# Gathers without a bound: a graph kernel's indirect DMAs drop the index comparison

## The chip, the cores and the metric

The kernel runs on one core of a Trainium2 chip. The metric is the device time of one execution in microseconds (us), lower is better. A profiled execution also gives a trace: every instruction of the engines PE (matrix products; PEld is its weight load), DVE (vector), ACT (scalar), POOL and SP, and the packets of the DMA queues. A change of less than 0.3% (about 13.5 us here) can't be told from none.

## The reference

A graph of 100000 nodes and 50000 edges, 64 features per node, passes through two graph convolutions and then three attention layers. Each layer reads rows of a table at the source of every edge (a gather) and sums what the edges bring into their destination. Cut to that:

```python
def _graph_conv(x, src, dst, out_norm_src, in_norm_dst, W, b):      # twice
    msg = (x * out_norm_src[:, None])[src]
    agg = jax.ops.segment_sum(msg, dst, num_segments=N_NODES)
    return (agg * in_norm_dst[:, None]) @ W + b
...
def _transformer_conv(x, src, dst, eattr, ...):                     # three times
    q, k, v, e = x @ Wq + bq, x @ Wk + bk, x @ Wv + bv, eattr @ We
    kj = k[src] + e
    alpha = jnp.sum(q[dst] * kj, axis=-1) / jnp.sqrt(jnp.float32(C))
    a = softmax of alpha over the edges of one dst
    out = jax.ops.segment_sum(a[..., None] * (v[src] + e), dst, num_segments=n)
    return out + x @ Ws + bs
...
x = _layernorm(x + two convolutions with relu)
x = _layernorm(x + three attention layers with prelu between them)
```

## The kernel before

The edges are sorted by destination and padded to 128 x 392: partition p holds 392 consecutive edges, and a chunk is 7 of these columns (T = 7), so that a pass over all edges has 56 chunks (CH). Node rows that have edges are computed edge by edge, and dense node rows apart from that, in the two convolutions.

The gathers are the work of POOL's queue. `gathers` (line 570) issues, for one chunk, seven indirect DMAs: each takes 128 indices, one per partition, from a column of an index tile and fetches 128 rows of 64 numbers (68 in the first convolution) from a table in memory. Six passes call it, in this order on POOL, 392 gathers each and 2352 in all:

- phase 0: rows of x at the destinations, into `x1b`. SP stores each chunk to `xd_rows`, and a chunk may be gathered again into the same buffer when that store has landed. SP loads the first dense rows (`xin`) only after the last of these stores. Meanwhile DVE, ACT and PE count the degrees of the nodes (line 1109 makes one-hot rows for it), and after that ACT stores the degrees into `ext`.
- two convolution passes, into `gs` from `ext` and from `tab_h1`; the chunk two before must have been read (`gc_msg`, DVE line 1404). DVE, ACT and PE compute the dense node rows of all attention layers beside them.
- three attention passes, into `gs` from `tab[l]`; PE must have transposed the chunk two before (`t_trg`, line 749 by `pair_transposes`). In the third of them POOL also issues seven scatters of finished rows per chunk (line 650, 392 in all).

After each pass POOL runs `fix`: one to three small gathers (line 584) and one small scatter (line 611), which mend the rows at the partitions' edges.

POOL takes its instructions in the order of the program, there is no planner. An indirect DMA with a bound gets that bound in a register, so the program has a register move ahead of every one of them; the move has the line of the call, and the semaphore that a chunk waits for is waited for at the move of its first gather. The bound itself is the table's last row (for example `NPAD - 1`), and an index above it would be skipped (`oob_is_err=False`). The indices of the gathers all lie inside their tables: padding edges point at rows of the padding.

Of the kernel before, what the change touches and what calls it, by code (L numbers as in the profile page):

```python
# [92 lines left out]
def gnn_kernel(nc, x, src, dst, eaT, W1, b1, W2, b2, layers, prelu_a, out):  # L93
    with ExitStack() as ctx:
# [3 lines left out]
        def sem(name):  # L98
            return ctx.enter_context(nc.semaphore(name))
# [161 lines left out]
        def ln_sems(name):  # L261
# [25 lines left out]
        ld = {k: [sem(f"{k}{b}") for b in range(2)] for k in  # L287
              "ld_hrow ld_ea ld_x1 ld_xin got gat scat st_xd st_agg st_hn st_hd st_t1 st_t2 st_od".split()}
# [250 lines left out]
        def _(pool):  # L539
# [30 lines left out]
            def gathers(phase, c, idx, table, bound, to, width):  # L570

                for t in range(T):
                    pool.indirect_dma_start(out=to(c % 2, t)[:, 0:width], out_offset=None, in_=table,  # L573
                                            in_offset=bass.IndirectOffsetOnAxis(ap=idx[:, c * T + t:c * T + t + 1], axis=0),
                                            bounds_check=bound, oob_is_err=False).then_inc(ld["got" if phase == 0 else "gat"][c % 2], 16)

            def opened(r):

# [38 lines left out]
            for c in range(CH):  # L617
                need(pool, ld["st_xd"][c % 2], 16 * (c // 2))
                gathers(0, c, stage_i[1], x, NPAD - 1, lambda b, t: x1b[b][:, t * D:(t + 1) * D], D)
# [3 lines left out]
            for r in range(2):  # L623
                opened(r)
                if r:
                    pool.wait_ge(S["idx_made"], 1)
                idx = stage_i[0] if r == 0 else gi[GI[r]]
                table, bound, width = (ext, NPAD - 1, XW) if r == 0 else (tab_h1, EPAD + P - 1, D)
                if r == 0:
                    pool.wait_ge(S["prepared"], 1)  # L630
                for c in range(CH):
                    need(pool, S["gc_msg"], r * CH + c - 1)
                    gathers(1 + r, c, idx, table, bound, lambda b, t: gs[b][:, t, :], width)
                fix(r)

            for l in range(3):
                r = 2 + l
                if l == 0:
                    for q in range(4):
                        pool.wait_ge(st_x1[q], 16 * 2 * QUADS)  # L640
                elif l == 1:
                    dense_done(pool)
                opened(r)
                idx = gi[GI[r]]

                def scatters(c):

                    pool.wait_ge(LS["LE"]["LE_out"], CH + c + 1)
                    for t in range(T):
                        pool.indirect_dma_start(out=out, out_offset=bass.IndirectOffsetOnAxis(ap=gi[3][:, c * T + t:c * T + t + 1], axis=0),  # L650
                                                in_=hnew[c % 2][:, t, :], in_offset=None, bounds_check=NPAD - 1,
                                                oob_is_err=False).then_inc(ld["scat"][c % 2], 16)

                for c in range(CH):
                    need(pool, S["t_trg"], l * CH + c - 1)
                    gathers(1 + r, c, idx, tab[l], NPAD + EPAD - 1, lambda b, t: gt[b][:, t * D:(t + 1) * D], D)
                    if l == 2 and c >= 2:
                        scatters(c - 2)
                if l == 2:
                    scatters(CH - 2)  # L660
                    scatters(CH - 1)
                fix(r)
# [1019 lines left out]
```

## Time and profile before

| what | us |
|---|---|
| three runs, median | 4509.52 |
| three runs, lowest to highest | 4506.82 to 4520.4 |
| the profiled execution | 4518.91 |
| its span, first to last instruction | 4516.8 |

The profiled execution lies 9.4 us (0.2%) above the median of the runs, and 2.1 us lie outside its span. Times in the trace count from the start of the span. A row of a group of instructions gives their number, their busy time and mean, and behind the bar the time that the engine idled right before them and what ended it; "issue" is idle time in which the engine waited for nothing that the profile shows.

### The profile page before, as it was taken

To read this page: it belongs to the slowest core of one execution; us is meant where nothing else is said; L and a number is where in the kernel's file an instruction comes from. 1 tells how busy PE (TensorE), PEld (TensorE's weight loads), DVE (VectorE), ACT (ScalarE), POOL (GpSimd) and SP (SyncE) were. 2 spreads that over 40 slices of the span, in tenths; PEclk is the share of its full clock that TensorE was granted. 3 is DMA by queue.
4 is the path that set the end of the run, shared out by engine and by line. 5 is a ranking of instruction groups with operands and counts; after the bars stand their busy time and mean duration, and the time that the engine had idled before them with its cause. 6 is when DMAs were issued, how large, how long until landed. Compare 5 with 4: busy or idle time off the path is not lost.

```text
span 4516.8 us, 70793 instructions
## 1 busy us (share of the span) xinstructions
PE 2821.3 (62%) x14011; PEld 2332.4 (52%) x14011; DVE 3251.8 (72%) x7557; ACT 2216.9 (49%) x7192; POOL 3106.7 (69%) x2791
## 2 busy tenths in 40 slices
PE   7991005888877888886667775777854444444442
PEld 2330004777766677675666664677744443444332
DVE  8996015888878999997778887788875555555554
ACT  6881004666556666664444442444424444444443
POOL 8885467666646555553777775777757777777774
PEclk9995556877776666666766655655555555555555
DMA  4449975555544554453444443444432222222221
GB/s 82 75 81 64 65 98 142 172 155 170 162 143 149 161 163 159 160 161 117 124 119 129 129 127 91 128 130 131 130 101 80 71 80 80 80 72 78 80 80 38
DMA packets 528078, 514.66 MB, mean 114 GB/s; under 512 B 276930, under 2 KB 419057, under 8 KB 527986
## 3 DMA queue, kind: packets, MB, share of 16 engines
q1 hardware_dynamic: 338738, 422.65, 30.5%
q0 software_dynamic: 88720, 89.48, 10.9%
q10 hardware_dynamic: 100528, 1.64, 4.4%
q14 instruction: 75, 0.61, 0.0%
q8 instruction: 17, 0.28, 0.0%
HBM read 218.37 MB, written 324.76 MB: 120 GB/s over the span
## 4 chain that ended last, share of the span: by engine, by line
POOL 24%; issue 24%; PE 10%; DVE 6%; DMA 3%; ACT 2%; POOLq 1%; DVEq 0%; ACTq 0%; SPq 0%
POOL gs L573 19%; POOL out L650 6%; PE ps L757 5%; PE ps L749 3%; DMA gs<-tab,gi 3%; ACT degrees_or_dense L845 1%; PE ps L754 1%; PE ps L741 1%; DVE msgF L1404 1%; POOLq L573 0%; DVE lne_sum L1062 0%; DVE degrees_or_dense L1066 0%; DVE nodes_or_dense L1081 0%; DVE aux_or_rows L1372 0%; ACT degrees_or_dense L839 0%
## 5 line engine op out<-in xcount | busy, mean ns | idle before, releaser
L573 POOL DMA_INDIRECT gs<-tab,gi x1176 | 1345.0, 1144 | 389.1 <-issue 362.2
L757 PEld LDWEIGHTS ps<-wpair,degrees_or_dense 128*128 128x128 f32 (+1 forms) x3584 | 690.9, 254 | 91.9 <-issue 45.9
L749 PE MATMUL ps<-ident,gs 128*128 128x128 f32 (+1 forms) x672 | 167.8, 399 | 900.7 <-DMA gs<-tab,gi 900.3
L757 PE MATMUL ps<-wpair,degrees_or_dense 128*128 128x128 f32 (+1 forms) x3584 | 722.5, 347 | 0.0
L573 POOL DMA_INDIRECT gs<-tab_h,gi x392 | 429.7, 1096 | 284.9 <-DVE msgF L1404 172.8
L573 POOL DMA_INDIRECT x1b<-in_x,stage_i x392 | 467.8, 1193 | 213.0 <-issue 128.5
L845 ACT ACTIVATE degrees_or_dense<-degrees_or_dense 128x64 f32<-128x64 f32 x1568 | 377.3, 243 | 458.5 <-DVE degrees_or_dense L1066 456.8
L749 PEld LDWEIGHTS ps<-ident,gs 128*128 128x128 f32 (+1 forms) x672 | 103.4, 191 | 958.1 <-issue 957.7
L573 POOL DMA_INDIRECT gs<-ext,stage_i x392 | 422.5, 1078 | 200.2 <-issue 121.3
L650 POOL DMA_INDIRECT out<-aux_or_rows,gi x392 | 413.3, 1054 | 135.8 <-issue 118.5
L741 PE MATMUL ps<-wkv,kvin 97*128 97x128 f32 x2352 | 504.0, 401 | 0.1
L741 PE MATMUL ps<-wqs,hdT 65*128 65x128 f32 x2352 | 492.2, 394 | 5.5 <-ACT hdT L1005 5.0
L741 PEld LDWEIGHTS ps<-wkv,kvin 97*128 97x128 f32 x2352 | 487.9, 313 | 0.8 <-issue 0.3
L749 PE MATMUL ps<-ident,nodes_or_dense 128*128 128x128 f32 x1344 | 285.6, 369 | 324.1 <-DVE nodes_or_dense L1365 148.6
L741 PEld LDWEIGHTS ps<-wqs,hdT 65*128 65x128 f32 x2352 | 474.9, 306 | 15.3 <-issue 7.8
L749 PEld LDWEIGHTS ps<-ident,nodes_or_dense 128*128 128x128 f32 x1344 | 200.7, 180 | 379.1 <-issue 369.5
L928 ACT COPY degrees_or_dense<-ps 128x384 f32<-128x384 f32 x448 | 211.3, 472 | 264.3 <-PE ps L749 263.2
L999 ACT COPY kvin<-ps 64x512 f32<-64x512 f32 x168 | 97.2, 579 | 482.6 <-PE ps L749 482.3
L670 PE MATMUL ps<-ehots_or_sums_and_output,oh_hi 128*128 128x392 f16 x1568 | 318.4, 332 | 6.6
L1005 ACT COPY hdT<-ps 64x896 f32<-64x896 f32 x168 | 150.0, 893 | 301.6 <-PE ps L806 301.6
L1109 DVE TENSOR_SCALAR ehots_or_sums_and_output<-io_lo,degrees_or_dense 128x784 f16<-128x784 f16 x784 | 294.8, 418 | 0.0
L845 ACT ACTIVATION_READ_ACCUMULATOR degrees_or_dense<-degrees_or_dense 128x1 f32 x1568 | 294.3, 188 | 0.0
(279 smaller groups left out, 6060.1 us busy)
## 6 DMA issues: line engine op xcount, KB each, us to landing
tab<-nodes_or_dense SPq DMA_DIRECT2D x336, 224.0 KB, 2.7
agg_blk<-aggF SPq DMA_DIRECT2D x280, 256.0 KB
hd_blk<-hd SPq DMA_DIRECT2D x168, 256.0 KB
tab<-aux_or_rows SPq DMA_DIRECT2D x168, 224.0 KB
hrow<-tab SPq DMA_DIRECT2D x168, 224.0 KB
ext<-in_x SPq DMA_DIRECT2D x56, 448.0 KB
xin<-in_x SPq DMA_DIRECT2D x112, 224.0 KB
out<-ehots_or_sums_and_output SPq DMA_DIRECT2D x112, 224.0 KB, 2.0
```

Source lines behind the costliest of these rows:

```text
L573: pool.indirect_dma_start(out=to(c % 2, t)[:, 0:width], out_offset=None, in_=table, in_offset=bass.IndirectOffsetOnAxis(ap=idx[:, c * T + ...
L650: pool.indirect_dma_start(out=out, out_offset=bass.IndirectOffsetOnAxis(ap=gi[3][:, c * T + t:c * T + t + 1], axis=0), in_=hnew[c % 2][:, ...
L670: m = pe.matmul(ps[k][:, h * 512:h * 512 + EC], lhs, rhs(h), start=start, stop=stop, skip_group_check=True)
L741: m = pe.matmul(to[:, t * width:(t + 1) * width], lhs(t), w, start=True, stop=True)
L749: m = pe.transpose(to[0:w * D, t // 2 * P:(t // 2 + 1) * P], tiles(t, w), ident[:, :])
L754: pe.matmul(to[:, 0:HC], ones16[:, :], bias3[k][:, :], start=True, stop=False, skip_group_check=True)
L757: m = pe.matmul(to[:, t * D:t * D + w], lhs[0:w, t // 2 * P:(t // 2 + 1) * P], wpair[k][0:w, 0:w], start=False, stop=t + 2 >= T, skip_grou ...
L845: m = act.activation(w["sq"][:, t, :], w["xc"][:, t, :], ACT.Square, accum_out=w["ss"][:, t:t + 1])
L928: act.copy(to[:, 0:3 * P], of[:, 0:3 * P])
L999: act.copy(to[:, 0:T:2, :], tiles(of[0:D, 0:4 * P]))
L1005: act.copy(hdT[0:D, :], psB[0:D, 0:T * P]).then_inc(S["t_hdT"], 1)
L1109: v.tensor_scalar(oh[q][k][:, :], io_lo[:, :], hl[k][1][:, bass.ds(j, 1)], None, ALU.is_equal)
```

## The change

The call in `gathers` loses its two arguments `bounds_check` and `oob_is_err`. With the bound goes the register move ahead of each of the 2352 gathers; the wait of a chunk then stands at its first gather itself. Without the arguments the call has its defaults: no bound, and an index out of range counts as an error. The scatters (line 650) and the gathers and scatters of `fix` (lines 584 and 611) keep their bound. No other instruction of any engine changes or changes place.

```diff
             def gathers(phase, c, idx, table, bound, to, width):
                 for t in range(T):
                     pool.indirect_dma_start(out=to(c % 2, t)[:, 0:width], out_offset=None, in_=table,
                                             in_offset=bass.IndirectOffsetOnAxis(ap=idx[:, c * T + t:c * T + t + 1], axis=0),
-                                            bounds_check=bound, oob_is_err=False).then_inc(ld["got" if phase == 0 else "gat"][c % 2], 16)
+                                            ).then_inc(ld["got" if phase == 0 else "gat"][c % 2], 16)
```

## Rows read from the trace of the kernel before

**Rows 1.** The chain that ended last, share of the span by engine (page).

```profile
POOL 24%; issue 24%; PE 10%; DVE 6%; DMA 3%; ACT 2%; POOLq 1%; DVEq 0%; ACTq 0%; SPq 0%
```

**Rows 2.** Busy time of each engine by stretch (x is the count of instructions).

```profile
core 0: us, PE busy (x) PEld busy (x) DVE busy (x) ACT busy (x) POOL busy (x), PEclk, DMA share, GB/s
15.00:340.00 325.00, 306.01 (x1506) 117.54 (x1507) 324.07 (x1156) 272.25 (x759) 262.98 (x196) 1.00 0.42 80
340.00:590.00 250.00, 15.93 (x77) 6.35 (x75) 68.81 (x159) 11.90 (x29) 125.37 (x118) 0.54 1.39 67
590.00:696.00 106.00, 1.00 (x3) 0.36 (x3) 19.48 (x41) 0.53 (x1) 79.67 (x81) 0.50 0.59 101
696.00:1319.00 623.00, 520.57 (x2739) 439.70 (x2740) 512.42 (x1005) 372.54 (x1548) 422.30 (x392) 0.75 0.53 162
1355.00:2068.00 713.00, 586.61 (x2789) 492.89 (x2789) 644.58 (x1178) 476.66 (x2344) 429.39 (x392) 0.66 0.50 159
2119.00:2713.00 594.00, 413.31 (x2188) 381.54 (x2189) 460.93 (x1157) 256.46 (x452) 456.38 (x392) 0.64 0.43 125
2755.00:3326.00 571.00, 435.46 (x2152) 400.09 (x2152) 451.56 (x1142) 250.88 (x438) 443.52 (x392) 0.57 0.44 128
3370.00:4444.00 1074.00, 463.71 (x2152) 431.25 (x2152) 604.86 (x1310) 503.48 (x1355) 837.44 (x764) 0.55 0.28 79
```

**Rows 3.** Groups of POOL, attention passes: 2119:2713, 2755:3326, 3370:4444 (its gathers, then scatters).

```profile
L573 POOL DMA_INDIRECT gs<-tab,gi x392 | 456.4, 1164 | 139.0 <-issue 123.0 <-PE ps L749 14.0 <-DMA tab<-frow,fixi 2.0
L573 POOL DMA_INDIRECT gs<-tab,gi x392 | 443.6, 1132 | 128.8 <-issue 120.3 <-PE ps L749 6.4 <-DMA tab<-frow,fixi 2.1
L573 POOL DMA_INDIRECT gs<-tab,gi x392 | 445.0, 1135 | 121.2 <-issue 118.9 <-DMA tab<-frow,fixi 2.1 <-PE ps L749 0.3
L650 POOL DMA_INDIRECT out<-aux_or_rows,gi x372 | 393.1, 1057 | 117.4 <-issue 113.0 <-DVE aux_or_rows L1081 4.4
```

**Rows 4.** Waits in the same three stretches: PE for the gathered rows.

```profile
PE ps L749 <- DMA gs<-tab,gi: 160.9, 47, 8.9
PE ps L749 <- DMA gs<-tab,gi: 126.0, 50, 7.0
PE ps L749 <- DMA gs<-tab,gi: 595.6, 55, 15.4
```

**Rows 5.** Groups of POOL, phase 0: 15:340, 340:590, 590:696.

```profile
L573 POOL DMA_INDIRECT x1b<-in_x,stage_i x196 | 263.5, 1345 | 62.3 <-issue 61.2 <-DMA xd_rows<-x1b 1.1
L573 POOL DMA_INDIRECT x1b<-in_x,stage_i x118 | 126.3, 1070 | 124.9 <-DMA xd_rows<-x1b 82.4 <-issue 42.5
L573 POOL DMA_INDIRECT x1b<-in_x,stage_i x80 | 80.3, 1004 | 26.3 <-issue 25.4 <-DMA xd_rows<-x1b 0.6 <-DMA ext<-in_x 0.3
```

**Rows 6.** Waits, 700:1320: DVE for the first dense rows.

```profile
DVE degrees_or_dense L1392 <- DMA xin<-in_x: 89.0, 1, 89.0
```

**Rows 7.** Groups of POOL, convolution passes: 696:1319, 1355:2068.

```profile
L573 POOL DMA_INDIRECT gs<-ext,stage_i x392 | 422.5, 1078 | 200.2 <-issue 121.3 <-DVE msgF L1404 78.9
L573 POOL DMA_INDIRECT gs<-tab_h,gi x392 | 429.7, 1096 | 284.9 <-DVE msgF L1404 172.8 <-issue 112.1
```

**Rows 8.** Instructions of lines 573 and 650: ns min/median/max, first and last start.

```profile
L573 POOLq MOVE  x2352: 29/29/29, 14.6 to 4428.2; - x196
L573 POOL DMA_INDIRECT gs<-tab,gi x1176: 992/999/2127, 2119.1 to 4442.3; - x196
L650 POOL DMA_INDIRECT out<-aux_or_rows,gi x392: 966/974/1963, 3404.2 to 4482.2; - x196
```

**Rows 9.** Timeline of POOL, two gathers in a row: start, us, idle before.

```profile
660.65 0.99 POOL L573 DMA_INDIRECT x1b<-in_x,stage_i  x1 [0.30 <-issue]
661.95 1.00 POOL L573 DMA_INDIRECT x1b<-in_x,stage_i  x1 [0.30 <-issue]
```

**Rows 10.** Groups of POOL: one that computes one number per partition.

```profile
L553 POOL IOTA io_part<- 128x1 f32 x1 | 0.1, 137 | 0.1
```

**Rows 11.** Groups of DVE, 15:340, the costliest.

```profile
L1109 DVE TENSOR_SCALAR ehots_or_sums_and_output<-io_lo,degrees_or_dense 128x784 f16<-128x784 f16 x754 | 283.5, 418 | 0.0
```

## The prediction

> **What bounds the kernel now.** I began with the chain of work that ended last, because it says which engine to look at: POOL has 24% of it, and another 24% is "issue", time in which an engine waited for nothing visible [rows 1]. The timeline tells whose that is: POOL runs a gather for 1.00 us, idles 0.30 us, and starts the next one 1.30 us after the one before [rows 9]. So a pass of POOL costs (busy plus 0.30 us) per DMA wherever nothing else holds it, and an average over the span is of no use; each stretch has to be asked by itself whether POOL is what ends last there.
>
> In the three attention passes it is. Of the first, 594 us long, POOL's gathers take 456.4 us and their issue gaps 123.0, together 579.4 or 98%; of the second, 571 us, 443.6 + 120.3 = 563.9 or 99%; of the third, 1074 us, gathers and scatters with their gaps take 445.0 + 118.9 + 393.1 + 113.0 = 1070.0 [rows 2, 3]. The other side of the same fact is that PE sits before its transposes and waits for gathered rows, for 160.9, 126.0 and 595.6 us [rows 4]. POOL itself waits for PE for only 14.0, 6.4 and 0.3 us [rows 3]. DVE is busy for 460.93 of 594 us in the first and less in the others [rows 2], so it isn't the next limit close by.
>
> In phase 0 there are three parts. Up to 340 us POOL runs without a break, 196 gathers at 1345 ns and gaps of 0.3 us [rows 5], while DVE is busy for 324.07 of 325 us [rows 2]. From 340 to 590 us it waits 82.4 us for the stores of the buffers that it fills [rows 5], in a stretch in which the DMA share is 1.39 [rows 2]: here DMA sets the pace. From 590 to 696 us POOL is alone again, 80 gathers at 1004 ns with 25.4 us of issue gaps, all but 0.9 us of it unhindered [rows 5]; DVE is busy for 19.48 of 106 us there [rows 2], and its first dense rows, which are loaded after the last store of this phase, cost it a wait of 89.0 us [rows 6]. So the end of phase 0 sets the start of the convolutions.
>
> In the two convolution passes POOL is not the limit: it waits 78.9 and 172.8 us for DVE to have read the buffers [rows 7], and in the second of them DVE is busy for 644.58 of 713 us [rows 2]. A faster gather only lengthens POOL's waits there, which is worth nothing.
>
> **The change part by part.**
>
> *The register moves.* 2352 moves of 29 ns go [rows 8]. They are not among POOL's busy time, and they run ahead of the DMAs: in a pass that POOL bounds, a gather follows the one before by 0.30 us [rows 9], the same gap whether or not a move has a wait. I cost them at nothing; what hides them is the 1.0 us of the DMA that POOL is at. Where POOL has just waited, the move stands bare; even at every one of the 168 chunks of the attention passes that would be 168 x 29 ns = 4.9 us, and POOL's waits for PE, 20.7 us over the three passes [rows 3], say that it is far fewer. A lower end of the gap itself is covered by the range.
>
> *The comparison.* No row shows a gather without it, and how the time of a gather divides is not to be seen, so its cost d per gather is bounded. Below: 0, if it costs nothing beside the rest of the work for 128 indices. Above: 137 ns, what POOL takes for a whole instruction that makes one number for each of 128 partitions [rows 10]; to compare 128 numbers inside an instruction that already has them should not take more. Between these the nearest rows are the two kinds of indirect DMA: a gather takes 992 ns at least and 999 in the median, a scatter 966 and 974 [rows 8], so a difference in the handling of the same 128 indices shows up as 25 ns; the register move, 29 ns, is of that size too. I take 25 ns.
>
> *How many gathers count.* The attention passes: 3 x 392 = 1176. The last part of phase 0: 80. Together 1256 that stand on the path without doubt, 1256 x 25 ns = 31.4 us. The first 196 of phase 0 count if a shorter gather is shorter there too. There they take 1345 ns instead of 1004 [rows 5], beside 754 one-hot instructions of 418 ns each on DVE [rows 11], so 341 ns of each are something other than the gather's own work, and the 25 ns may vanish in it: from 0 to 196 x 25 = 4.9 us, and I take half, 2.5 us. What is gained there is kept through the DMA-bound part, since that lasts until the same stores are done and then fewer gathers are left. The 118 in the middle and the 784 of the convolutions count nothing.
>
> The Trainium skill, SBUF — State Buffer, section "Who interferes with whom", says that DVE's `tensor_scalar` can run in a mode that holds a port pair it shares with GpSimd (POOL) for the whole instruction, and that GpSimd is then fully blocked. By that rule the first 196 gathers would end when the port comes free, and the sum would be 31.4 us instead of 33.9. The trace agrees as far as it goes, with the 1345 against 1004 ns; that it is this port, no run here shows.
>
> *Cover at the other end.* Gains on POOL last until PE no longer waits for rows. In the first two attention passes that is 160.9 and 126.0 us [rows 4], or 410 and 321 ns per gather, above the upper bound of d; so nothing is given back there. In the third it is far more.
>
> *The sum.* 31.4 + 2.5 = 33.9 us, which takes the profiled execution from 4518.9 to 4485.0 us. That execution is 9.4 us above the median of the runs; against the median the forecast is 4509.5 - 33.9 = 4475.6, say 4476 us, 0.75% faster.
>
> **The rivals.**
>
> *No change.* The comparison is done beside other work on the indices, d is below 9 ns, and 1452 x 9 ns = 13 us is what a measurement can't tell. For it speaks that the minimum and the median of 1176 gathers lie within 7 ns of each other [rows 8], as of a fixed procedure; against it, that scatters and gathers do differ by 25 ns. The time would be 4497 to 4520, with 4507 as its middle.
>
> The Trainium skill, DMA: Bandwidth & Descriptors, section "Anatomy of one DMA — SWDGE (gpsimd) path", says that most of the fixed 2 us of such a DMA is the receipt of its write and that generating descriptors is a small part. By that rule a shorter issue changes nothing, and the time stays at 4510 us. The trace disagrees in the attention passes: DMAs follow each other every 1.3 us [rows 9], so the landings overlap, and the issue is what adds up.
>
> *A large gain.* The comparison is made index by index and costs 50 to 137 ns. Then 1452 gathers give 73 to 199 us: 4311 to 4437 us. For it speaks that a gather takes 999 ns for 128 indices, 7.8 ns per index [rows 8], in which a test per index could well be one of some ten steps; against it, that nothing in the rows shows such steps.
>
> *Slower.* The call without its arguments treats an index out of range as an error. If the indices are then still tested, and what prepares an error report comes on top, a gather becomes longer by the size of the only known difference, 25 ns: 33.9 us the other way, 4543 us. It decides from 9 ns on, that is when an undisturbed gather takes more than 1.01 us. Against it: without a bound there is nothing given to compare with.
>
> **How the numbers follow.** The forecast (d from 10 to 50 ns, 4437 to 4497 us) gets 0.42, the large gain 0.13, no change 0.35 and slower 0.10. With differences under 0.3% (13.5 us) indistinguishable, that is 0.55 faster, 0.35 the same, 0.10 slower. The predicted time is that of the forecast, 4476. The range for 8 in 10 must hold the forecast and no change whole, so it goes up to 4525, and takes about half of the large gain, down to d = 93 ns (1452 x 93 = 135 us): 4375 to 4525. The forecast's own range is 4437 to 4497.
>
> **What would show it.** In the changed trace there are no moves at line 573, and undisturbed gathers of phase 0's end take about 0.97 us instead of 1.00, with a gap still at 0.30; scatters stay at 974 ns. The attention passes shrink by about 10 us each (392 x 25 ns), the third as much as the others, and the convolution passes keep 623 and 713 us with longer waits for DVE. The prediction is wrong if the median gather stays within 9 ns of 999, if the gap moves instead of the busy time (each 0.01 us of it is 14 us), or if the third attention pass gains and the first two don't, which would mean that PE or DVE and not POOL set their pace.

## The result, and the profile after

| | before | after |
|---|---|---|
| median of the runs, us | 4508.17 (4 runs, 4504.19 to 4520.4) | 4439.53 (4 runs, 4438.71 to 4441.4) |
| profiled execution, us | 4518.91 | 4438.71 |
| its span, us | 4516.8 | 4436.7 |

The ratio is 0.9844 [0.9825, 0.9863]: 1.56% or 68.6 us faster, twice the 33.9 us of the forecast.

The instructions of the two lines, as in [rows 8] (ns min/median/max, then first and last start in us):

```profile
L573 POOL DMA_INDIRECT gs<-tab,gi x1176: 938/947/2117, 2095.4 to 4362.2; - x196
L573 POOL DMA_INDIRECT x1b<-in_x,stage_i x392: 938/1344/2268, 14.9 to 671.4; - x196
L573 POOL DMA_INDIRECT gs<-ext,stage_i x392: 938/944/1933, 672.7 to 1291.5; - x196
L573 POOL DMA_INDIRECT gs<-tab_h,gi x392: 938/944/1932, 1332.0 to 2042.0; - x196
L650 POOL DMA_INDIRECT out<-aux_or_rows,gi x392: 969/972/1961, 3348.8 to 4402.1; - x196
```

The moves are gone from line 573. An attention gather takes 947 ns in the median and 938 at least, where it took 999 and 992: 52 and 54 ns less. The scatters, which kept their bound, stay as they were (974 before, 972 now). The gap behind a gather is still 0.30 us, as this row of the timeline of POOL shows (start, us, idle before); it answers to [rows 9]:

```profile
650.21 0.94 POOL L573 DMA_INDIRECT x1b<-in_x,stage_i  x1 [0.30 <-issue]
```

The groups of POOL by stretch answer to [rows 3, 5]: the three attention passes (2095 to 2667, 2711 to 3272, 3315 to 4363 us; of the third its gathers, then its scatters), and the first and the last part of phase 0 (15 to 340, 590 to 673 us).

```profile
L573 POOL DMA_INDIRECT gs<-tab,gi x392 | 436.3, 1113 | 136.8 <-issue 124.7 <-PE ps L749 10.3 <-DMA tab<-frow,fixi 1.9
L573 POOL DMA_INDIRECT gs<-tab,gi x392 | 433.1, 1105 | 129.6 <-issue 127.6 <-DMA tab<-frow,fixi 2.0
L573 POOL DMA_INDIRECT gs<-tab,gi x392 | 430.3, 1098 | 121.2 <-issue 119.2 <-DMA tab<-frow,fixi 2.0
L650 POOL DMA_INDIRECT out<-aux_or_rows,gi x371 | 380.3, 1025 | 118.4 <-issue 112.7 <-DVE aux_or_rows L1081 5.7
L573 POOL DMA_INDIRECT x1b<-in_x,stage_i x197 | 264.5, 1343 | 62.1 <-issue 60.9 <-DMA xd_rows<-x1b 1.2
L573 POOL DMA_INDIRECT x1b<-in_x,stage_i x65 | 61.8, 950 | 21.5 <-issue 21.5
```

Where POOL runs undisturbed, at the end of phase 0, the mean fell from 1004 to 950 ns. In the first part of phase 0 it didn't fall at all: 1345 before, 1343 now. In the attention passes the means fell by 51, 27 and 37 ns, though the undisturbed gather is 53 shorter; in the third the scatters' mean fell from 1057 to 1025 without an edit to them.

The same passes by stretch, as in [rows 2]:

```profile
core 0: us, PE busy (x) PEld busy (x) DVE busy (x) ACT busy (x) POOL busy (x), PEclk, DMA share, GB/s
2095.00:2667.00 572.00, 416.70 (x2191) 384.57 (x2191) 461.30 (x1158) 257.45 (x454) 436.31 (x392) 0.64 0.44 129
2711.00:3272.00 561.00, 425.14 (x2142) 392.77 (x2143) 448.32 (x1134) 249.61 (x436) 433.12 (x392) 0.60 0.44 129
3315.00:4363.00 1048.00, 461.17 (x2152) 428.16 (x2152) 606.34 (x1310) 503.49 (x1355) 810.40 (x763) 0.55 0.29 80
```

They are 22, 10 and 26 us shorter than in [rows 2]. They still belong to POOL: gathers and issue gaps fill 436.3 + 124.7 = 561.0 of 572 us, 433.1 + 127.6 = 560.7 of 561, and with the scatters 430.3 + 119.2 + 380.3 + 112.7 = 1042.5 of 1048. PE still waits for rows there, so shorter gathers still count; its waits for gathered rows, the counterpart of [rows 4]:

```profile
PE ps L749 <- DMA gs<-tab,gi: 129.4, 39, 8.2
PE ps L749 <- DMA gs<-tab,gi: 129.9, 50, 7.1
PE ps L749 <- DMA gs<-tab,gi: 572.2, 54, 15.5
```

And the two convolution passes, beside [rows 7] (these two rows are of the whole span):

```profile
L573 POOL DMA_INDIRECT gs<-ext,stage_i x392 | 405.3, 1034 | 214.8 <-issue 111.2 <-DVE msgF L1404 103.6
L573 POOL DMA_INDIRECT gs<-tab_h,gi x392 | 398.1, 1015 | 314.9 <-DVE msgF L1404 207.4 <-issue 107.5
```

POOL's waits for DVE grew from 78.9 + 172.8 = 251.7 to 311.0 us. The passes begin 659.3 and 763.4 us before what follows them, against 658.9 and 764.4 (from the first starts of each group, 672.7, 1332.0 and 2095.4 after): nothing gained, as nothing was expected.

One caution on the pair of profiles: their spans differ by 80.1 us, 11.5 more than the medians. The profiled execution of before was late in phase 0. Its convolutions begin at 695.8 us; an execution with the same bounded gathers (the third experiment below) has them at 677.3, and the change at 672.7. This start moves by some 20 us from one execution to the next (677 to 701 us in the five traces whose phase 0 keeps a bound), so what phase 0 gains can't be read from a pair of profiles.

### The profile page after: what moved, and what is told of

The parts are those of the page before. It is cut to its first block, busy times and chain, and to the rows that moved or that the text cites. A ratio compares the mean times of both kernels' runs of the same rounds, so it can differ in the third digit from the quotient of the medians.

```text
span 4436.7 us, 68441 instructions
## 1 busy us (share of the span) xinstructions
PE 2822.3 (64%) x14011; PEld 2334.2 (53%) x14011; DVE 3256.2 (73%) x7557; ACT 2217.4 (50%) x7192; POOL 2992.1 (67%) x2791
## 4 chain that ended last, share of the span: by engine, by line
POOL 34%; issue 17%; PE 9%; DVE 6%; ACT 2%; DMA 1%; DVEq 0%; POOLq 0%; ACTq 0%; SPq 0%
POOL gs L573 26%; POOL out L650 8%; PE ps L757 5%; PE ps L749 2%; ACT degrees_or_dense L845 1%; PE ps L754 1%; PE ps L741 1%; DVE msgF L1404 1%; DVE lne_sum L1062 0%; DVE degrees_or_dense L1066 0%; DVE nodes_or_dense L1081 0%; DVE aux_or_rows L1372 0%; ACT degrees_or_dense L839 0%; DVE lna_sum L1062 0%; DMA gs<-tab,gi 0%
## 5 line engine op out<-in xcount | busy, mean ns | idle before, releaser
L573 POOL DMA_INDIRECT gs<-tab,gi x1176 | 1299.7, 1105 | 387.6 <-issue 371.5
L573 POOL DMA_INDIRECT gs<-tab_h,gi x392 | 398.1, 1015 | 314.9 <-DVE msgF L1404 207.4
L573 POOL DMA_INDIRECT gs<-ext,stage_i x392 | 405.3, 1034 | 214.8 <-issue 111.2
L650 POOL DMA_INDIRECT out<-aux_or_rows,gi x392 | 401.5, 1024 | 137.0 <-issue 118.5
```

## The experiments

Three theories stood at the start. "The comparison" is short here for all that POOL does more for a gather with a bound; what that is in detail no trace shows. Theory 1: the comparison itself costs POOL time. Theory 2: what costs is being ready to skip rows, so a bound whose violation is an error would be as short as no bound. Theory 3: it is the register or the move ahead of the gather.

**The DMA alone.** A small program: POOL issues 56 DMAs of one kind, then 56 of the next, and no other engine works. The kinds are told apart by line.

```
for c in range(R):
    pool.indirect_dma_start(out=to[:, c * D:(c + 1) * D], out_offset=None, in_=x, in_offset=off(idx, P, c), bounds_check=NPAD - 1, oob_is_err=False).then_inc(landed, 16)
settle(R)
for c in range(R):
    pool.indirect_dma_start(out=to[:, c * D:(c + 1) * D], out_offset=None, in_=x, in_offset=off(idx, P, c)).then_inc(landed, 16)
```

> Gathers and scatters alone on POOL, nothing else running, 56 of each kind one after the other (the rest of the computation is left out): 128 rows with the bound, without it, with the bound and an error for a bad index, with the bound from one register made once, with a bound that half the indices exceed; then 64 and 32 rows with and without; rows of 512 numbers with and without (8 each); scatters with and without. Theory 1, the comparison with each index costs the time: about 992 ns with a bound whatever else differs (skip, error, register made once), 938 without, and the difference shrinks with the indices, 54, 27, 13 ns for 128, 64, 32. Theory 2, what costs is being ready to skip rows: the error form takes about 938, and the difference stands at about 54 ns whatever the number of rows. Theory 3, the register costs: the form with one register made once takes 938. For scatters theory 1 expects the same 54 ns, 972 to 918.

Its groups of POOL (busy us, mean ns, idle before), and ahead of them the instructions of L48 (ns min/median/max). L48 has the bound, L51 none, L54 the bound in its error form, L58 the bound in one register made once, L61 a bound that skips half of the rows; L64 and L67 are 64 indices with and without bound, L70 and L73 32 indices; L82 and L85 are scatters with and without.

```profile
L48 POOL DMA_INDIRECT to<-in_x,idx x56: 992/997/1186, 4.2 to 76.0; - x56
L54 POOL DMA_INDIRECT to<-in_x,idx x56 | 56.6, 1010 | 21.9 <-issue 19.6 <-DMA to<-in_x,idx 2.3
L48 POOL DMA_INDIRECT to<-in_x,idx x56 | 56.0, 1000 | 20.0 <-issue 20.0
L61 POOL DMA_INDIRECT to<-in_x,idx x56 | 55.8, 996 | 21.9 <-issue 19.7 <-DMA to<-in_x,idx 2.2
L58 POOL DMA_INDIRECT to<-in_x,idx x56 | 55.8, 996 | 19.0 <-issue 16.8 <-DMA to<-in_x,idx 2.3
L82 POOL DMA_INDIRECT rows<-to,place x56 | 55.1, 984 | 20.2 <-issue 16.8 <-DMA wide<-in_x,place 3.4
L85 POOL DMA_INDIRECT rows<-to,place x56 | 54.2, 968 | 21.1 <-issue 19.6 <-DMA rows<-to,place 1.4
L51 POOL DMA_INDIRECT to<-in_x,idx x56 | 52.9, 944 | 18.5 <-issue 16.8 <-DMA to<-in_x,idx 1.7
L64 POOL DMA_INDIRECT to<-in_x,idx x56 | 52.5, 938 | 18.8 <-issue 16.7 <-DMA to<-in_x,idx 2.1
L70 POOL DMA_INDIRECT to<-in_x,idx x56 | 50.6, 904 | 18.9 <-issue 16.8 <-DMA to<-in_x,idx 2.1
L67 POOL DMA_INDIRECT to<-in_x,idx x56 | 50.4, 900 | 21.8 <-issue 20.1 <-DMA to<-in_x,idx 1.7
L73 POOL DMA_INDIRECT to<-in_x,idx x56 | 48.4, 863 | 21.6 <-issue 19.9 <-DMA to<-in_x,idx 1.7
```

The bound costs 53 ns with everything else out of the way: 997 in the median against 944 (the mean of L48, 1000, holds the program's first gather of 1186 ns). Theory 2 falls as to skipping: the error form is the longest of all (1010). Theory 3 falls: one register for all is as long as a move ahead of every gather (996 against a median of 997). Of theory 1 it holds that any bound costs POOL time, but not the price per index: 53 ns at 128 indices, 38 at 64 and 41 at 32, so most of it is paid once per DMA. Whether that is comparing or something else that a bound brings with it, these runs don't tell. The gather as a whole behaves so too: 944 ns for 128 rows, 863 for 32, or 0.84 ns per row more. And skipping half of the rows saves POOL nothing. A scatter pays only 13 to 16 ns for its bound (medians of 982 and 969, means of 984 and 968), where theory 1 expected 54.

**The moves kept.** The change, with a register move written ahead of every gather again.

```diff
+            spare = pool.alloc_register("spare")
                 for t in range(T):
+                    pool.reg_mov(spare, bound)
```

> The changed kernel with the 2352 register moves put back, without a bound. Theory 1 and 2 (the work is inside the gather): no difference from the changed kernel, 4440 us, gathers at 938 ns. Theory 3 (the move costs): back at 4508 us.

Measured 4441.04 us (5 runs), ratio to before 0.9843 [0.9828, 0.9859], against 0.9844 for the change. All that its trace has at the line of the move (575), and its gathers in the attention passes:

```profile
L575 POOLq EVENT_SEMAPHORE  x5: 43/43/2341, 659.6 to 3312.7; - x5
L576 POOL DMA_INDIRECT gs<-tab,gi x1176: 940/947/2327, 2100.0 to 4364.4; - x196
```

The moves aren't there: where before shows 2352 of them [rows 8], line 575 has none, only five instructions on semaphores. Nothing in the program reads the register that they were to write, which is the likely reason. So this run is the change once more, and confirms its time and its 947 ns; on the moves it says nothing.

**One register.** Before, with each bound in a register that is written once; the moves go, the comparison stays.

```diff
+                if bound not in regs:
+                    regs[bound] = pool.to_reg(bound)
...
-                                            bounds_check=bound, oob_is_err=False)
+                                            bounds_check=regs[bound], oob_is_err=False)
```

> The kernel before, bound kept, but each bound is put into a register once instead of before every gather. Theory 1 and 2: no gain, 4508 us within 0.3%, gathers at 992 ns. Theory 3: most of the gain, 4440 us.

Measured 4507.97 us (12 runs), ratio 0.9994 [0.9984, 1.0004]: no change. Its rows:

```profile
L575 POOLq MOVE  x3: 29/29/29, 14.6 to 2101.4; - x3
L578 POOL DMA_INDIRECT gs<-tab,gi x1176: 991/1000/2117, 2102.1 to 4427.8; - x196
L578 POOL DMA_INDIRECT gs<-ext,stage_i x392: 991/997/1965, 677.3 to 1296.1; - x196
```

Three moves are left of 2352, and nothing is gained. This kernel and the change differ only in the bound, as neither has 2352 moves: 4508 us against 4441 in the run above, on the same chip, and 1000 against 947 ns. So the whole gain is the bound's. (Moves without a bound were not measured.) This execution (span 4502.4) is also the better partner for the trace of the change, as its phase 0 wasn't late.

**The attention passes alone** leave the comparison out.

```diff
-                                            bounds_check=bound, oob_is_err=False)
+                                            **({} if phase >= 3 else dict(bounds_check=bound, oob_is_err=False)))
```

> The bound is dropped in the three attention passes only. By the accounting of the forecast with the measured 53 ns: 1176 x 53 ns = 62 us of the 69, so 4446 us. Rival: a good part of the gain comes from elsewhere (phase 0 started the convolutions 22 us earlier in the profiled pair), then 4460 us or more.

Measured 4448.57 us (4 runs) against 4511.3 on that chip, ratio 0.9858 [0.984, 0.9877]: 64 us at the ratio, 55 to 72 by its interval. 1176 gathers by 53 ns are 62.3 us. Nearly the whole gain is here.

**Phase 0 alone** (`phase == 0` in the same place) and **the convolutions alone** (`phase in (1, 2)`).

> The bound is dropped in phase 0 only. By the accounting with 53 ns: the 80 unhindered gathers of its last part give 4.2 us and the 196 beside the one-hot instructions nothing, so 4507 us against 4511. Rival: phase 0 is worth what the profiled pair showed there, 22 us, so 4489 us.

> The bound is dropped in the two convolution passes only. By the accounting POOL isn't the limit there: no gain, 4511 us within 0.3%, and POOL's waits for DVE grow by about 784 x 53 ns = 42 us. Rival: the passes are partly bound by POOL, then up to 42 us faster.

Phase 0 alone: 4503.64 us (12 runs) against 4512.13, ratio 0.998 [0.9968, 0.9991], 4 to 14 us faster. The 80 gathers at its end by 53 ns are 4.2 us, at the edge of that interval; all 392 would be 20.8, far outside. The 118 in the middle, which wait for stores, may have given something too: 198 x 53 ns = 10.5 us lies inside, so that they give nothing is not shown. Its first 325 us (15 to 340 us):

```profile
L573 POOL DMA_INDIRECT x1b<-in_x,stage_i x197 | 265.0, 1345 | 61.3 <-issue 61.0 <-DMA xd_rows<-x1b 0.3
```

Without a bound the mean is still 1345, so the early gathers give nothing.

The convolutions alone: 4509.79 us (12 runs), ratio 0.9993 [0.9982, 1.0003], no change. What the gathers save comes back as waits for DVE, 112.7 + 207.3 = 320.0 us in these groups of POOL, where before had 251.7 [rows 7]:

```profile
L573 POOL DMA_INDIRECT gs<-ext,stage_i x392 | 408.5, 1042 | 220.6 <-DVE msgF L1404 112.7 <-issue 108.0
L573 POOL DMA_INDIRECT gs<-tab_h,gi x392 | 399.2, 1018 | 314.7 <-DVE msgF L1404 207.3 <-issue 107.5
```

**Beside one kind of DVE work.** Why do the early gathers take 1345 ns with or without the comparison? A second small program: 21 gathers with a bound (L90) and 21 without (L93) beside one kind of DVE instruction at a time, issued back to back.

```
onehot=(270, lambda k: v.tensor_scalar(ho[k][:, :], h[:, :], a[:, 0:1], None, ALU.is_equal)),
...
product=(170, lambda k: v.tensor_tensor(f(o[k]), f(a), f(b), ALU.mult)),
scan=(100, lambda k: v.tensor_tensor_scan(o[k][:, :], a[:, 0:512], b[:, 0:512], 0.0, ALU.mult, ALU.add)),
...
sum=(180, lambda k: v.tensor_reduce(o[k][:, 0:7], f(a).rearrange("p (t c) -> p t c", t=7), AX, ALU.add)))
```

> 21 gathers with a bound, 21 without and 21 scatters on POOL, beside one kind of DVE instruction issued without a break at a time: none, the one-hot (two-byte 784 numbers, compared with one), a copy, a product of two tiles, a scan, a scalar product (four-byte 448 numbers), a sum; the rest of the computation is left out. Theory A, some kinds hold POOL up until they end, and then the comparison's 53 ns vanish in the hold-up: beside the one-hot both gathers take 1345 to 1355 ns, beside kinds that don't hold it up 997 and 944. Rival, the hold-up is added to the gather's own work: the gather without a bound is 53 ns shorter beside every kind.

Durations of the gathers, ns min/median/max. The DVE instructions take 415 ns (one-hot), 619 (product), 1200 (scan) and 608 (sum) in the mean.

```profile
L90 POOL DMA_INDIRECT bound_none<-in_x,idx x21: 996/1000/1184, 4.3 to 30.5; - x21
L90 POOL DMA_INDIRECT bound_onehot<-in_x,idx x21: 1050/1055/1091, 91.3 to 118.5; - x21
L90 POOL DMA_INDIRECT bound_product<-in_x,idx x21: 1154/1302/1307, 306.7 to 338.7; - x21
L90 POOL DMA_INDIRECT bound_scan<-in_x,idx x21: 1148/1926/1931, 435.2 to 479.0; - x21
L90 POOL DMA_INDIRECT bound_sum<-in_x,idx x21: 996/1000/1050, 711.7 to 737.9; - x21
L93 POOL DMA_INDIRECT free_none<-in_x,idx x21: 943/947/962, 33.2 to 58.3; - x21
L93 POOL DMA_INDIRECT free_onehot<-in_x,idx x21: 971/1028/1032, 121.3 to 147.8; - x21
L93 POOL DMA_INDIRECT free_product<-in_x,idx x21: 943/1300/26748, 341.6 to 400.7; - x21
L93 POOL DMA_INDIRECT free_scan<-in_x,idx x21: 1637/1926/1932, 482.6 to 527.0; - x21
L93 POOL DMA_INDIRECT free_sum<-in_x,idx x21: 943/947/967, 740.5 to 765.5; - x21
```

Alone and beside sums the comparison costs its full 53 ns; beside one-hots 27; beside products and scans 2 and 0. Copies are like one-hots (medians of 1053 and 1022); beside scalar products only the form with a bound ran for more than one gather (1145). With products and scans the gathers fall into step with DVE. The 170 products start from 304.7 to 395.2 us, so one starts every 90.5 / 169 = 0.536 us; three are 1.61 us, and a gather with its gap is 1.30 + 0.30 = 1.60. The scans start every 1.115 us; two are 2.23, and a gather with its gap is 1.93 + 0.30 = 2.23. Read so, a gather that must wait for a step of DVE ends at the same step whether it has 53 ns of work more or less.

That one-hots alone would give 1345 ns missed: they give 1055. But in the kernel a round on DVE is one instruction of line 1110 and two of line 1109. The timeline of the changed kernel in its first part (start, us, engine, line):

```profile
102.77 1.36 POOL L573 DMA_INDIRECT x1b<-in_x,stage_i  x1 [0.30 <-issue]
...
103.89 0.24 DVE L1110 TENSOR_SCALAR oh_hi<-io_hi,degrees_or_dense 128x128 f16<-128x128 f16 x1
...
104.43 1.36 POOL L573 DMA_INDIRECT x1b<-in_x,stage_i  x1 [0.30 <-issue]
...
104.72 0.24 DVE L1110 TENSOR_SCALAR oh_hi<-io_hi,degrees_or_dense 128x128 f16<-128x128 f16 x1
...
105.55 0.23 DVE L1110 TENSOR_SCALAR oh_hi<-io_hi,degrees_or_dense 128x128 f16<-128x128 f16 x1
...
106.09 1.35 POOL L573 DMA_INDIRECT x1b<-in_x,stage_i  x1 [0.30 <-issue]
```

A round starts every 0.83 us, a gather every 1.66, which is two rounds, and each time 0.54 us behind the start of a round (104.43 - 103.89, 106.09 - 105.55). And it ends as an instruction of line 1110 ends: 102.77 + 1.36 = 104.13 = 103.89 + 0.24, and 104.43 + 1.36 = 105.79 beside 105.55 + 0.23 = 105.78. Two one-hots and their small companion set the step, and the 53 ns are lost in it. That the step is the cause is read from this agreement; a run with another round length was not made.

The Trainium skill, SBUF — State Buffer, section "Who interferes with whom", says that `tensor_reduce` never contends with GpSimd (POOL) on trn2, and that a DVE instruction with both inputs in SBUF contends with GpSimd's reads of SBUF. The trace agrees on the sums (1000 and 947 ns, as alone) and shows the two-input product holding gathers (1302 against 1000). The page also tells of a probe in which `tensor_tensor` did not stall such DMAs; for this gather the measurement differs, and it decides.

**The error form.** Before, with an index out of range as an error, which is the mechanism of the slower rival.

```diff
-                                            bounds_check=bound, oob_is_err=False)
+                                            bounds_check=bound, oob_is_err=True)
```

> The kernel before with every main gather's bound kept, but an index above it counts as an error instead of being skipped. From the gathers alone (1315 against 1301 ns from start to start): 1256 x 14 ns = 18 us slower than before, 4530 us, so that the gain comes from dropping the bound and not from leaving the skipping form. Rival, the skipping form is what costs and the stretch alone misled: faster, towards 4440 us.

Measured 4533.61 us (12 runs) against 4527.53 on that chip, ratio 1.0014 [1.0, 1.0028], 0 to 13 us more, where 18 were expected from 14 ns at 1256 gathers. Its attention gathers:

```profile
L573 POOL DMA_INDIRECT gs<-tab,gi x1176: 1007/1013/2248, 2124.3 to 4460.5; - x196
```

The 14 ns are there in the median (1013 against 999); in the time they are hardly to be told from nothing. The means of the three passes rose by less, by 2, 15 and 2 ns (1166, 1147 and 1137, against 1164, 1132 and 1135 in [rows 3]), so most of the 14 ns were lost in what holds gathers up. The rival was right that error handling costs when there is a bound, and wrong in that a call without a bound becomes longer.

**The scatters too.** The change, and the 392 scatters of the last pass without their bound. An edge that is no row of the output used to be skipped; here it writes to spare rows behind the output, some 15 thousand rows more. DVE makes these indices in three instructions instead of one, once per execution.

```diff
...
-                                                in_=hnew[c % 2][:, t, :], in_offset=None, bounds_check=NPAD - 1,
-                                                oob_is_err=False).then_inc(ld["scat"][c % 2], 16)
+                                                in_=hnew[c % 2][:, t, :], in_offset=None).then_inc(ld["scat"][c % 2], 16)
...
-            order(v.scalar_tensor_tensor(out=te[0][:, :], in0=hl[0][1][:, :], scalar=float(NPAD), in1=ef[:, 1, :],
-                                         op0=ALU.mult, op1=ALU.add))
+            order(v.scalar_tensor_tensor(out=chunks(te[0]), in0=io_row[0][:, :, 1:SL], scalar=float(NPAD), in1=chunks(ef[:, 1, :]),
+                                         op0=ALU.add, op1=ALU.subtract))
+            order(v.tensor_tensor(te[0][:, :], te[0][:, :], hl[0][1][:, :], ALU.mult))
+            order(v.tensor_tensor(te[0][:, :], te[0][:, :], ef[:, 1, :], ALU.add))
...
-    out = nc.dram_tensor("out_0", (NPAD, D), F32, kind="ExternalOutput").ap()
+    out = nc.dram_tensor("out_0", (NPAD + EPAD, D), F32, kind="ExternalOutput").ap()
```

> On top of the change the 392 scatters lose their bound as well; the rows that the bound made them skip (those of edges that aren't the last of their destination) go to spare rows behind the output instead, so about 15 thousand more rows of 256 bytes are written. From the scatters alone (1287 against 1274 ns from start to start): 392 x 13 ns = 5 us below the changed kernel, 4435 us. Rival 1: a scatter's bound costs what a gather's does, 53 ns: 4419 us. Rival 2: the added writes cost more than that, above 4442 us.

Measured 4429.6 us (5 runs) against 4512.13, ratio 0.9818 [0.9804, 0.9831]. The scatters:

```profile
L650 POOL DMA_INDIRECT out<-aux_or_rows,gi x392: 957/962/1981, 3347.9 to 4388.3; - x196
```

This is the shortest time measured. The version was run once more beside the change itself, on one chip:

> The changed kernel once more, beside the next one on the same chip: 4440 us, ratio 0.984.

> The kernel without a bound at the scatters too, once more beside the changed kernel: 10 us below it, as the third attention pass of its profile says (1097 against 1111 us). Rival: the 10 us between the two calls were the chip's, and the two are within 5 us here.

The change gave 4463.55 us (4 runs, 4459.44 to 4482.25), ratio 0.9861 [0.9839, 0.9884] to before's 4527.53; with the scatters 4451.59 (5 runs, 4446.9 to 4453.98), ratio 0.9835 [0.9815, 0.9855]. The runs don't overlap, the two intervals do: some 12 us better, or 0.27%, where 392 x 13 ns = 5.1 us were expected. Both pairs of traces place it in the third attention pass (first gather to POOL's last DMA): 1110.8 to 1096.9 us in the first pair, 1114.9 to 1104.3 in this one. But it isn't on the same DMAs: in the first pair the scatters' mean fell from 1025 to 981 ns and the gathers' rose from 1098 to 1107; in this one the gathers' fell from 1106 to 1082 and the scatters' stayed (1027 and 1028), though their median fell from 974 to 959. What goes beyond the shorter issue stays open.

## Why the prediction was wrong

**The step that failed is the price of the comparison.** The prediction took d = 25 ns from "the nearest rows": the difference between a gather and a scatter in [rows 8], and a register move. The runs show 53 ns, in the kernel and alone. With 53 in its own sum, 1256 x 53 ns = 66.6 us, against 68.6 measured (62 to 79 by its interval). The mechanism was right, and the count as far as it was tested; the size was half. The bounds 0 to 137 held d. The forecast's own range of 4437 to 4497 us held the time by luck, at its edge: it ended at d = 50, below the 53, and counted 196 gathers that gave nothing, and 1452 x 53 ns = 77 us would lie outside it. (Its upper end belongs to d = 9; d = 10, as written, gives 4495.) Gather and scatter differ by less than the bound costs because the scatter also had a bound, and pays for it too (13 to 16 ns): the difference of two bounded instructions told nothing of the bound's own price.

**The first 196 gathers** were counted with half of their saving, 2.5 us. They gave nothing, 1345 and 1343 ns in the mean: they move in DVE's step. The Trainium skill, SBUF — State Buffer, section "Who interferes with whom", would have had it so, by its rule that GpSimd is fully blocked while DVE holds the shared port pair; the trace agrees in what these gathers gained, less so beside one-hots alone, where 27 of the 53 ns were left, and that it is this port no run here shows.

**The moves** were costed at nothing, and gave nothing when they went with the bound kept (ratio 0.9994). **The gap** stayed at 0.30 us. **The convolutions** gave nothing, and their saving turned into waits for DVE. **The end of phase 0** was counted with 80 gathers; there a gather fell by 54 ns. That the 118 before them count nothing is open (4 to 14 us for all of phase 0). **PE's cover** held: 129.4, 129.9 and 572.2 us of waiting are left.

**The attention passes**, "about 10 us each (392 x 25 ns), the third as much as the others", missed in size and in shape. Against the one-register execution, whose gathers are those of before, the passes with what lies between them (first gather to first gather, in the third to POOL's last DMA) went from 637.5 to 615.6, from 616.2 to 604.0 and from 1135.7 to 1110.8 us: 21.9, 12.2 and 24.9 us, together 59.0 of the 62.3 that 1176 x 53 ns give. The second gains least in the other traces too: it takes 614.9 to 616.6 us in the four whose bound skips there (before, one register, phase 0, convolutions) and 599.3 to 608.8 in the six without it. As far as the means tell, they are unequal because a gather's time holds more than its own work, some 1164 - 999 = 165 ns in the first pass before (mean less median; alone the two are equal, 996 and 997), and this hold-up doesn't stay put: in the second pass it rose from 133 to 158 ns per gather (1132 - 999, 1105 - 947) and took half of the gain; in the third, gathers kept 37 of 53 ns, 14.5 us, and the scatters' mean fell by 32 ns, which over 392 is 12.5 us more. That shorter gathers shift the scatters out of DVE's way fits the experiment beside DVE; it was argued, not shown.

**The rivals.** No change, by which the issue of such a DMA doesn't matter, is refuted by the time and by the full passes: undisturbed DMAs follow each other every 0.94 + 0.30 = 1.24 us now, with hold-ups every 561.0 / 392 = 1.43 in the first attention pass, and this spacing is the pace of the passes. (The 1.3 us that the prediction reads as of the attention passes [rows 9] are of the end of phase 0; in the first attention pass of before it was 579.4 / 392 = 1.48.) The Trainium skill, DMA: Bandwidth & Descriptors, section "Anatomy of one DMA — SWDGE (gpsimd) path", calls generating descriptors a small part of the fixed 2 us. What the prediction drew from that, no change, the time refutes where the DMAs follow each other back to back. The large gain began at 50 ns, so the measured 53 lie just inside it, but its reason fell: the price is not per index (53, 38 and 41 ns at 128, 64 and 32), and 999 / 128 = 7.8 ns per index was a wrong reading of a nearly fixed cost. Its times, 4311 to 4437 us, also lie below the measured 4439.5. The slower rival fell with the gather's 947 ns.

## What to carry to other kernels

Where an engine's queue of small DMAs sets the pace, the price of one option of the call times the number of DMAs on the path is a first estimate of the gain (53 ns came through almost whole, 14 ns only in part), so measure that option in a program of 56 DMAs alone before estimating it from another instruction that may have the same option. Count only those stretches where the queue is what ends last: here 1256 of 2352 gathers, the rest being paced by DVE, by stores, or by DVE's step. Indices that are in range by construction need no bound, and spare rows at the end of a table can take the place of skipping (here as many as there are edges with their padding).

## What the runs showed of the hardware that was not expected

An indirect DMA costs POOL nearly the same for 32 rows as for 128: 863 and 944 ns, each with a gap of about 0.3 us. A row of 512 numbers in place of 64 costs it nothing either (1002 and 949 ns with and without bound, 8 each), and a skipped row saves it nothing (996).

Four DMAs of POOL were held until DVE's whole run of instructions was over. In the program beside DVE work this one was, beside 240 scalar instructions on 448 columns back to back (timeline of POOL: start, us):

```profile
597.59 53.71 POOL L93 DMA_INDIRECT free_scalar<-in_x,idx  x1 [1.73 <-DMA bound_scalar<-in_x,idx]
```

It ended at 651.30 us; the last of the 240 started at 650.7 and took 0.44. Three others were held for 26.7, 16.7 and 17.8 us beside products, one-hots and copies, and ended 0.8 to 0.9 us behind the last of these. All four came right behind a pause of POOL of 1.7 to 3.2 us. Most DMAs beside the same instructions were not held so (1055 ns beside one-hots); what decides which was not tried.

POOL also pauses with nothing visible to wait for, such as 3.24 us ahead of the 26.7 us above: after every 112 or so indirect DMAs in the second small program (3.0 to 3.3 us) and in the first five passes of the kernel (mostly 1.5 to 3.3 us), and after 112 and later 128 in the first small program (3.2 to 3.6 us). In the third attention pass, where scatters run between the gathers, there is no such pause. The cause was not tried either.
